# Order of statistics and scale on VectorE in the expert stages

## The diff under test

In the loop over the groups on VectorE, the scale of group g is put ahead of the statistics of group g + 2. The statistics of groups 0 and 1 still come ahead of the loop. Nothing else is changed.

```diff
                 for g in range(2):
                     statistics(g)
                 for g in range(G):
+                    scale(g)
                     if g + 2 < G:
                         statistics(g + 2)
-                    scale(g)
```

## The program it belongs to

```python
def _layernorm(x, axis=-1, eps=1e-05):
    m = jnp.mean(x, axis=axis, keepdims=True)
    v = jnp.var(x, axis=axis, keepdims=True)
    return (x - m) / jnp.sqrt(v + eps)
...
def _L0_ffn_ref(x, gate_w, w1, w2):
    xf = x.reshape(N, D)                                   # 8192 x 256
    probs = jax.nn.softmax(xf @ gate_w.T, axis=-1)         # 8 experts
    scores_sel = _xmoe_route(probs)                        # threshold, 1024 rows per expert
    h = jax.nn.gelu(jnp.einsum('nd,efd->enf', xf, w1), approximate=False)
    y_e = jnp.einsum('enf,edf->end', h, w2)
    y = jnp.einsum('ne,end->nd', scores_sel, y_e)
...
x = x + 0.5 * _L0_ffn_ref(_layernorm(x, axis=-1), gate_w, w1, w2)
x = x + _L0_attn_ref(_layernorm(x, axis=-1), ...)
x = x + 0.5 * _L0_ffn_ref(_layernorm(x, axis=-1), gate_w, w1, w2)
```

## The kernel as it stood

| what | value |
|---|---|
| time, median of 3 runs | 2778.96 us (2778.82 to 2782.81) |
| profiled execution | 2778.75 us, span 2777.0 us |
| busy over the span: TensorE, VectorE, ScalarE, GpSimd | 87%, 59%, 62%, 34% |
| ScalarE's first square root of a group in the first stage | starts at 7.40 us |
| ScalarE's copy of the logits of the second half, first stage | starts at 61.20 us |
| first input of the second stage lands, VectorE starts | 2438.30 us |
| ScalarE's copy of the logits of the second half, second stage | starts at 2495.22 us |

### One profiled run, no edit

One profiled execution on the slowest core, in us unless ns is written; L12 is line 12 of the kernel. 1 busy time (PEld: TensorE's weight loads), 2 busy tenths in 40 slices (PEclk: granted clock), 3 DMA queues, 4 the chain that ended last, 5 costly groups with the idle time before them and its releaser, 6 DMA issues. The chain is left out here.

```text
span 2777.0 us, 102912 instructions
## 1 busy us (share of the span) xinstructions
PE 2428.1 (87%) x45278; PEld 1876.2 (68%) x45278; DVE 1627.0 (59%) x3400; ACT 1709.3 (62%) x2183; POOL 933.4 (34%) x1511
## 2 busy tenths in 40 slices
PE   7388645688999999999999999999999999972887
PEld 4255422466787888887787878778788888842554
DVE  7833179788776777566766656677642111167431
ACT  7222134557778787778778777877777767662221
POOL 1178710233222224422222442222243222110787
PEclk9598866799999999999999999999999999986988
DMA  6656511212212122212212221221222111162565
GB/s 225 180 98 107 71 42 31 64 55 59 60 56 63 54 58 62 73 55 67 55 56 65 68 66 55 66 57 56 62 77 59 48 43 51 51 213 69 108 105 72
DMA packets 185103, 207.18 MB, mean 75 GB/s; under 512 B 35984, under 2 KB 151712, under 8 KB 184480
## 3 DMA queue, kind: packets, MB, share of 16 engines
q1 hardware_dynamic: 158880, 165.60, 19.9%
q0 software_dynamic: 24576, 34.10, 7.7%
q10 hardware_dynamic: 1152, 0.26, 0.0%
HBM read 131.68 MB, written 76.02 MB: 75 GB/s over the span
## 5 line engine op out<-in xcount | busy, mean ns | idle before, releaser
L1816 PEld LDWEIGHTS at_mix<-at_val,at_ew 128*64 128x64 f32 x34816 | 1214.0, 137 | 191.3 <-issue 19.8
L1338 ACT ACTIVATE at_ew<-at_ring 128x1024 f32<-128x1024 f32 (+1 forms) x1280 | 1125.4, 898 | 329.7 <-PE at_ring L1798 322.4
L1816 PE MATMUL at_mix<-at_val,at_ew 128*64 128x68 f32 x34816 | 1251.0, 223 | 1.6 <-issue 0.7
L1798 PE MATMUL at_ring<-at_qT,at_kT 98*64 98x512 bf16 (+3 forms) x5120 | 694.0, 351 | 37.4 <-ACT at_ew L1338 25.9
L1259 POOL TENSOR_SCALAR_AFFINE_SELECT at_ew<-at_ew 128x256 f32<-128x256 f32 x512 | 248.8, 488 | 1026.2 <-ACT at_ew L1338 1024.7
L1623 DVE TENSOR_TENSOR at_mixed<-at_mix,at_prob 128x272 f32<-128x272 f32 x256 | 112.3, 439 | 483.2 <-PE at_mix L1816 480.5
L1798 PEld LDWEIGHTS at_ring<-at_qT,at_kT 98*64 98x64 bf16 x5120 | 224.2, 111 | 95.7 <-ACT at_ew L1338 40.8
L1281 POOL TENSOR_TENSOR at_val<-at_vo,at_val 128x256 f32<-128x256 f32 x384 | 273.8, 733 | 7.5
L356 POOL DMA_INDIRECT out_dram<-ffn_xn,ffn_idx_all x128 | 202.9, 1586 | 52.1 <-issue 34.4
L1881 PE MATMUL at_side<-at_w_all,at_turned 128*64 128x512 f32 (+1 forms) x1024 | 202.8, 542 | 17.5 <-ACT at_turned L1354 13.2
L346 POOL DMA_INDIRECT ffn_xn<-table,ffn_idx_all x128 | 125.0, 976 | 276.4 <-DMA ffn_idx_all<-ffn_idx_hi 238.1
(11 more groups left out here) (249 smaller groups left out, 2705.1 us busy)
## 6 DMA issues: line engine op xcount, KB each, us to landing
table<-ffn_xn SPq DMA_DIRECT2D x32, 512.0 KB, 6.4
q_parts<-at_parts SPq DMA_DIRECT2D x64, 192.0 KB, 2.6
k_parts<-at_parts SPq DMA_DIRECT2D x64, 192.0 KB, 3.0
at_qT<-q_parts SPq DMA_DIRECT2D x128, 96.0 KB
at_kT<-k_parts SPq DMA_DIRECT2D x64, 192.0 KB
ffn_front<-in_L_attn_x_dram SPq DMA_DIRECT2D x16, 512.0 KB, 4.8
ffn_w_in<-in_L_ffn_w_dram SPq DMA_DIRECT2D x32, 256.0 KB, 3.8
at_xin<-out_dram SPq DMA_DIRECT2D x32, 256.0 KB, 6.8
```

What stands on the lines that cost most here:

```text
L1338: act.activation(ew[u % NE_BUF][:, a:b], ring[u % 2][:, a:b], ACT.Exp).then_inc(s["exp_ready"], 1)
L1798: lastm = pe.matmul(ring[u % 2][h:h + HALF, at:at + (CH - t) * P], kT[q][:, kc + j * P + h:kc + j * P + h + HALF], qT[q][:, qc + t * P:qc ...
L1816: m = pe.matmul(mix[block_of[u] % 2][h:h + HALF, t * K * VW:(t + 1) * K * VW], ew[u % NE_BUF][:, col + h:col + h + HALF], val[q][:, tile0 ...
```

## Forecast, written ahead of the run

The prediction took VectorE to bound each front's start, then ScalarE, TensorE and VectorE at nearly the same pace, about 2.6 us per group. 2 x 1.9 = 3.8 us off 2779.0 gave 2775.2 us, range 2771.0 to 2778.6.

## Timing with the edit

Run time stayed within half a per cent, down by 0.16%.

The change made the kernel faster by a small amount that stands clear of the spread: 2778.34 us (median of 12 runs, 2776.24 to 2782.68) against 2783.32 us for the kernel before, timed beside it (12 runs, 2778.82 to 2787.16). The ratio is 0.9984 with a 95% interval of 0.9977 to 0.9992; 0.16% of 2783.32 us is 4.5 us, the interval 2.2 to 6.4 us (the two medians lie 5.0 us apart). The profiled execution took 2777.28 us, its span is 2775.5 us.

The account below looks back on a forecast made before the run.

Parts of the forecast that it names:

- One group's statistics leave the way to the first scale: Start of each expert stage's front: VectorE's first scale comes after 8.88 instead of 10.81 us, 1.93 us earlier.
- The shift reaches the end of each stage: Both expert stages: gathers wait for the slot list, so the earlier start passes to the stage's end, 1.9 us each.
- The steady pace stays: Loop behind the first scale: about 2.6 us per group unchanged, since no work leaves ScalarE or TensorE.
- A new wait for the square root: Rival, both fronts: ScalarE held 0.2 us in each of 16 groups, 6.4 us against 3.8 won, 2781.6 us; no separate chance.
- most likely a change within 0.2%: Whole kernel: chance 0.82 for within 0.2%, 0.13 for faster and 0.05 for slower by over 0.2%.

## Review

### Why the prediction was right in its main cause and wrong about the steady pace

The main cause of the measured gain is the early first scale, the reciprocal and shift that VectorE hands to ScalarE: ScalarE's first normalising run comes 4.29 us behind VectorE's first statistics in the first stage instead of 6.18 us, 4.35 us instead of 6.18 us in the second, 1.9 and 1.8 us won, the lead. The two together, 3.7 us, are most of the measured 4.5 us (2.2 to 6.4).

**One group's statistics leave the way to the first scale, 1.93 us per stage.** Right, by the figures above. With one idle group of statistics put back ahead of the first scale, in the new order, the kernel took 0.9995 (0.9987 to 1.0004) of the time before, where the change alone took 0.9984 (0.9977 to 0.9992): by the middle values most of the gain went with the lead.

**The shift reaches the end of each stage.** Right, as far as the spread lets one see. In the first stage GpSimd's first gather follows ScalarE's copy of the second half's logits by 67.1 us before and after the change. With VectorE's start delayed so that the first normalising run came 10.3 us later in both stages, the kernel became 18.9 us slower (1.0068, interval 1.0052 to 1.0083), and in the first stage GpSimd's last scatter was 12.7 us late. Changed in one stage alone, the kernel took 0.9993 and 0.9992 of the time before; each interval still holds no change, and the two multiply to nearly the ratio of both.

**The steady pace stays, because no work is taken off ScalarE or TensorE.** This step failed: it put the loop behind the first scale at nothing, looking at work and not at order. In the old order VectorE could aggregate the statistics of two groups ahead only when ScalarE's normalising of a group had ended and freed their buffer, and the shift of the next group stood behind that: a loop through both engines of 2.58 us per group. With the scale ahead of that wait the loop is gone and the pace is VectorE's own work, 2.53 us. Over ten steps up to the first logits copy (ScalarE's copy of the first half's logits) that makes 0.5 us. The rest is an idle time of 0.2 to 0.5 us on VectorE, which lengthened one step by 0.3 to 0.4 us in six of the eight old fronts and in none of the eight new ones; why the new ones lack it stays open. Together it is 0.8 to 1.0 us per stage: from the first normalising run to the first logits copy 28.6 us in the old order and 27.7 us in the new, with TensorE given idle work ahead of the front. It shows only where TensorE starts fast; with equally slow first logits (TensorE's first four logits matmuls) of 3.07 us the stretch to the second logits copy was 49.55 us in the old order and 49.49 us in the new. So the front, the part of a stage up to that copy, gains 1.9 us per stage, and up to 2.8 where TensorE starts fast. The measured 4.5 us (2.2 to 6.4) agrees with the sum of either, 3.8 or 5.6 us, so the time alone does not show how much of the second part reaches the end.

**A new wait for the square root could cost 0.2 us in each group.** It did not come in each group. In the first stage ScalarE waited 4.8 us in three places for a variance, and 4.0 us in two places before, all at the start; the new wait is 0.67 us, once. Behind that its period in the chain of the second stage is 2.59 us per group, where it was 2.58 us.

**2775.2 us, and most likely a change within 0.2%.** The ratio, 0.9984, does lie within 0.2%, and the forecast was 2775.2 / 2779.0 = 0.9986. The interval, 0.9977 to 0.9992, leaves no change out. That 2778.34 us lies inside the forecast range, 2771.0 to 2778.6, is partly luck: 2779.0 us was the median of three runs, while the kernel before has a median of 2783.32 us over twelve. From that start the same 3.8 us give 2779.5 us, and the time came out 1.2 us below that.

**What the fronts gained beyond the lead in the profiled pair goes with TensorE's speed.** The fronts ended 2.4 and 3.1 us earlier behind their first statistics, 0.5 and 1.2 us more than the lead. In the first stage the first logits took 3.07 us instead of 3.51 us. In the second stage they were slower, 3.09 us instead of 2.03 us, and the part up to the first logits copy took 0.45 us longer; but the part from there to the second copy took 20.52 us instead of 22.19 us, which leaves the 1.2 us. In the kernel before TensorE had been idle 2.15 us for the first logits copy; the granted clock then read 0.66 and 0.50 of 2.4 GHz in two stretches of 2 us (0.50 is the 1.2 GHz level), and the next logits and transposes took 2.85 and 1.90 us. After the change it had been idle 1.60 us there, the clock stayed at 1.00, and the same two took 1.98 and 1.04 us. The windows are columned: busy time of TensorE, its weight loads, VectorE, ScalarE and GpSimd, then the granted clock, the DMA share and GB/s; first before, then after.

```profile
2472.00:2474.00 2.00, 0.34 (x1) 0.30 (x2) 1.85 (x11) 2.00 (x5) 0.00 (x0) 1.00 0.22 90
2474.00:2476.00 2.00, 2.00 (x4) 0.73 (x3) 1.48 (x10) 1.18 (x3) 0.00 (x0) 0.66 0.00 0
2476.00:2478.00 2.00, 2.00 (x9) 1.51 (x7) 1.77 (x6) 0.00 (x0) 0.00 (x0) 0.50 0.03 8
```

```profile
2468.00:2470.00 2.00, 0.68 (x2) 0.44 (x3) 1.90 (x12) 2.00 (x5) 0.00 (x0) 1.00 0.04 16
2470.00:2472.00 2.00, 2.00 (x12) 1.18 (x10) 1.97 (x10) 0.83 (x2) 0.00 (x0) 1.00 0.00 0
```

It goes either way. With TensorE given idle work ahead of the front, the clock fell to 0.50 there in both stages of the new order too, and the part between the two logits copies took 22.1 and 22.2 us. Over all sixteen fronts, the five whose clock fell at this place had TensorE idle for 2.15 to 2.75 us before it and took 22.1 to 22.2 us for this part; the eleven others had it idle for 1.60 to 1.92 us and took 20.5 us. So a front that is fast up to the first copy can lose 1.7 us behind it. The Trainium skill's page "TensorE: Matmul & The Clock Gate", Part 1, says that the same kernel runs a different number of slow matmuls from one run to the next. The traces here agree: the first stage in the new order, the same instructions, had first logits of 3.07 us in the kernel after and 1.88 us where only that stage was changed.

### What to carry to other kernels

At the start of a pipeline, put the operation that releases the next engine ahead of the look-ahead work; the gain is that work once per stage, and a shift of the front came out at the end here, 18.9 of 20.6 us with the delayed start. In the loop, follow each buffer wait: where the wait of one group stands in front of the release of another, two engines are tied into a loop, and the pace can be the loop's and not that of the busier engine (here 2.58 us against 2.53). And a gain of a few us in 2780 can't be read from one pair of profiles, whose parts vary by more: time it over many runs, and read the profile for the places.

### What the runs showed of the hardware

GpSimd's scatters are issued back to back, about 1.6 us each, but in about half of the experts one of the eight took 1.7 to 2.7 us. It is longest when it begins just behind the start of VectorE's run of four bf16 instructions that picks the next list of slots: all scatters of 2.5 us or more in the eight profiles began 0.03 to 0.17 us behind such a start. In the timelines of the first stage, after the change a scatter started at 265.28 us, 0.10 us behind the start of such a run, and took 2.60 us, until 0.18 us behind the fourth instruction; before the change it started at 266.19 us, 1.72 us into the run, and took 1.72 us. After, then before:

```profile
265.18 0.67 DVE L643 TENSOR_TENSOR ffn_front<-ffn_digits,ffn_hi 128x1024 bf16<-128x1024 bf16 x1
265.28 2.60 POOL L356 DMA_INDIRECT out_dram<-ffn_xn,ffn_idx_all  x1 [0.30 <-issue]
...
267.21 0.49 DVE L649 TENSOR_SCALAR ffn_front<-ffn_front,ffn_part 128x1024 bf16<-128x1024 bf16 x1
...
268.19 1.56 POOL L356 DMA_INDIRECT out_dram<-ffn_xn,ffn_idx_all  x1 [0.30 <-issue]
268.21 0.70 DVE L644 TENSOR_TENSOR ffn_front<-ffn_digits,ffn_lo 128x1024 bf16<-128x1024 bf16 x1
```

```profile
264.47 0.67 DVE L643 TENSOR_TENSOR ffn_front<-ffn_digits,ffn_hi 128x1024 bf16<-128x1024 bf16 x1
...
266.19 1.72 POOL L356 DMA_INDIRECT out_dram<-ffn_xn,ffn_idx_all  x1 [0.30 <-issue]
```

Long scatters of 2.5 us and more stand behind old and new fronts alike (three in the unchanged first stage of the run that changed the second alone: 2.63, 2.62 and 2.65 us). With them, and with how fast the first expert runs (38.9 to 42.1 us from the first gather to the gathers behind its scatters), the expert part varied from 208.0 to 214.4 us over the profiles, more than the gain of a front. The Trainium skill's page "SBUF — State Buffer", section "SBUF: two separate sides", says that VectorE and GpSimd share a pair of ports by an exclusive lock, so that GpSimd can't write the descriptors of its DMAs while certain VectorE instructions run. The trace agrees in part: the scatter of 2.60 us lasted until VectorE's run of four was over, but the one at 268.19 us took its usual 1.56 us with the next run beside it. What decides between the two was not tried.
